# Graph aggregation with layernorm on one core: nine sections of 896 rows and one single row block in place of nine of 768, one of 1024 and two single blocks

## The diff under test

All nine sections but no wide one: HALF is 448 (7 row blocks a section), a load of 16 blocks is 56 KB a partition, and one single row block is left at the end. Six sections run in the loop; the last three and the single block have their loads written out, with a place in the ring, and the count to wait for, for each. z is turned back by three matmuls of 128 columns and two of 64 columns with 64 output partitions each. Scaled rows are written over xc, and go out in three stores: eight sections at once, section nine, the single block. u and x come in one load each. The host lays adj out to match (not shown).

```diff
-HALF = 3 * P
+HALF = 448
 CB = 2 * HALF // P
 TB = 16
 TILES = ROWS // TB
 SLOT = TB * 2 * HALF
 SLOTS = 3
-LOOPED = 9
+SECTIONS = 9
+LOOPED = 6
 TOGETHER = 3
 MAIN = LOOPED * TILES
-WIDE = 4 * P
-WIDE_TB = 4
-SINGLE_LOADS = [[24, 24, 16], [18, 14, 10, 8, 6, 4, 2, 2]]
-DIRECT = [0, 2]
-XPARTS = 4
+SECTION_LOADS = [[16, 16, 16, 16], [16, 16, 16, 16], [16, 16, 16, 8, 4, 2, 2]]
+USED = [MAIN + 4, MAIN + 8, MAIN + 15]
+EARLY = SECTIONS - 1
+SINGLE_ROW = SECTIONS * CB
+SINGLE_LOADS = [20, 16, 12, 6, 4, 2, 2, 2]
+def last_places():
+    widths = [b * 2 * HALF for loads in SECTION_LOADS for b in loads] + [b * P for b in SINGLE_LOADS]
+    taken = [(s * SLOT, (s + 1) * SLOT, MAIN - SLOTS + s + 1) for s in range(SLOTS)]
+    places = []
+    at = 0
+    for n, width in enumerate(widths):
+        if at + width > SLOTS * SLOT:
+            at = 0
+        used = max(count for first, end, count in taken if first < at + width and at < end)
+        places.append((at, width, used))
+        taken.append((at, at + width, MAIN + n + 1))
+        at += width
+    return places
+LAST = last_places()
...
-            for i in range(XPARTS):
-                part = slice(i * XB * D, (i + 1) * XB * D)
-                sp.dma_start(xd_flat[:, part], u_rows[:, part]).then_inc(x_loaded[i], 16)
-                sp.dma_start(xc_flat[:, part], x_rows[:, part]).then_inc(x_loaded[i], 16)
+            sp.dma_start(xd_flat[:, :], u_rows[:, :]).then_inc(u_loaded, 16)
+            sp.dma_start(xc_flat[:, :], x_rows[:, :]).then_inc(x_loaded, 16)
...
+            for n, (at, width, used) in enumerate(LAST):
+                sp.wait_ge(tile_used, used)
+                sp.dma_start(adj_ring[:, at:at + width],
+                             adj_last[first:first + P * width].rearrange("(p c) -> p c", p=P)
+                             ).then_inc(last_loaded[n], 16)
+                first += P * width
...
+            for k in range(HALF // P):
+                nc.tensor.matmul(z[:, k * P:(k + 1) * P], aggT[:, k * P:(k + 1) * P], ident[:, :],
+                                 start=False, stop=False)
+            for h in range(2):
+                last = nc.tensor.matmul(z[h * D:(h + 1) * D, HALF - D:HALF], aggT[:, HALF - D:HALF],
+                                        ident[:, h * D:(h + 1) * D], start=False, stop=True)
...
+            first = 0
+            for k, blocks in enumerate(SECTION_LOADS[-1]):
+                pe.wait_ge(last_loaded[n], 16)
+                if k == len(SECTION_LOADS[-1]) - 3:
+                    start_z(pe, EARLY, EARLY * CB)
+                    nc.tensor.matmul(z1[:, 0:D], ident[:, :], xc[:, SINGLE_ROW, :], start=True, stop=False)
+                multiply(pe, LAST[n][0], blocks, first)
+                first += blocks
+                n += 1
+            first = 0
+            end = sum(SINGLE_LOADS[:-1])
+            for k, blocks in enumerate(SINGLE_LOADS[:-1]):
+                pe.wait_ge(last_loaded[n], 16)
+                multiply_single(pe, LAST[n][0], blocks, first, end)
+                first += blocks
+                n += 1
+                if k == 0:
+                    turn_back(pe, EARLY)
+            pe.wait_ge(last_loaded[n], 16)
+            for b in range(SINGLE_LOADS[-1]):
+                at = LAST[n][0] + b * P
+                nc.tensor.matmul(z1[:, 0:D], adj_ring[:, at:at + P], xd[:, first + b, :], start=False, stop=False)
+            pe.wait_ge(acc1_copied, 1)
+            nc.tensor.matmul(z1[:, 0:D], aggT1[:, :], fold[:, :], start=False, stop=True).then_inc(z1_ready, 1)
...
+            act.wait_ge(z_begin, EARLY + 1)
+            act.dma_start(out_rows[:, 0:EARLY * CB * D], xc_flat[:, 0:EARLY * CB * D]).then_inc(out_stored, 16)
+            act_section(act, EARLY, USED[-1])
+            act.wait_ge(z_begin, SECTIONS + 1)
+            act.dma_start(out_rows[:, EARLY * CB * D:SINGLE_ROW * D],
+                          xc_flat[:, EARLY * CB * D:SINGLE_ROW * D]).then_inc(wide_stored, 16)
+            act.wait_ge(tile_used, USED[-1] + len(SINGLE_LOADS) - 1)
+            nc.scalar.copy(aggT1[:, :], acc1[:, 0:P]).then_inc(acc1_copied, 1)
...
+            act.dma_start(out_rows[:, SINGLE_ROW * D:ROWS * D], y1[:, :]).then_inc(last_stored, 16)
...
-            nc.vector.tensor_tensor(y[:, 0:cb], z[:, 0:cb * D].rearrange("p (b d) -> p b d", d=D),
-                                    rstd[:, 0:cb].unsqueeze(2).to_broadcast([P, cb, D]),
+            nc.vector.tensor_tensor(xc_flat[:, bass.ds(row0 * D, HALF)].rearrange("p (b d) -> p b d", d=D),
+                                    z[:, 0:HALF].rearrange("p (b d) -> p b d", d=D),
+                                    rstd[:, :].unsqueeze(2).to_broadcast([P, CB, D]),
                                     ALU.mult).then_inc(z_begin, 1)
```

More of the change, by code:

```diff
@@ L19, with build @@
 SLOTS = 3
-LOOPED = 9
+SECTIONS = 9
+LOOPED = 6
 TOGETHER = 3
 MAIN = LOOPED * TILES
-WIDE = 4 * P
-WIDE_CB = 2 * WIDE // P
-WIDE_ROW0 = LOOPED * CB
-WIDE_TB = 4
[L29 to L34, removed]
-SINGLE_LOADS = [[24, 24, 16], [18, 14, 10, 8, 6, 4, 2, 2]]
-DIRECT = [0, 2]
-LOADS = [MAIN + WIDE_TILES, MAIN + WIDE_TILES + len(SINGLE_LOADS[0])]
-XPARTS = 4
-XB = ROWS // XPARTS
+SECTION_LOADS = [[16, 16, 16, 16], [16, 16, 16, 16], [16, 16, 16, 8, 4, 2, 2]]
[3 more added lines that the diff above has]
+SINGLE_LOADS = [20, 16, 12, 6, 4, 2, 2, 2]
 P_DROP = 0.1
 EPS = 1e-5
-def build(nc, x, adj_tiles, adj_wide, adj_single, u, out):
+def last_places():
[12 more added lines that the diff above has]
+LAST = last_places()
+def build(nc, x, adj_tiles, adj_last, u, out):
     f32 = mybir.dt.float32
@@ L75, in build @@
         xd_sum = sb("xd_sum", [P, ROWS])
[L76 to L87, removed]
+        aggT = sb("aggT", [P, HALF])
+        sq = sb("sq", [P, CB, D])
+        sq_sum = sb("sq_sum", [P, CB])
+        std = sb("std", [P, CB])
+        rstd = sb("rstd", [P, CB])
+        aggT1 = sb("aggT1", [P, P])
+        sq1 = sb("sq1", [P, D])
+        sq_sum1 = sb("sq_sum1", [P, 1])
+        std1 = sb("std1", [P, 1])
+        rstd1 = sb("rstd1", [P, 1])
+        y1 = sb("y1", [P, D])
         acc = bank("acc")
         z = bank("z")
-        acc1 = [bank(f"acc1_{i}") for i in range(2)]
-        z1 = [bank(f"z1_{i}") for i in range(2)]
-        x_loaded = [sem(f"x_loaded{i}") for i in range(XPARTS)]
+        acc1 = bank("acc1")
+        z1 = bank("z1")
+        u_loaded = sem("u_loaded")
+        x_loaded = sem("x_loaded")
         adj_loaded = [sem(f"adj_loaded{i}") for i in range(SLOTS)]
-        last_loaded = [sem(f"last_loaded{i}") for i in range(PLACES)]
+        last_loaded = [sem(f"last_loaded{i}") for i in range(len(LAST))]
         tile_used = sem("tile_used")
@@ L119, in build @@
         out_stored = sem("out_stored")
+        wide_stored = sem("wide_stored")
         last_stored = sem("last_stored")
@@ L137, in _ @@
                                  adj_tiles[r * SLOTS + s]).then_inc(adj_loaded[s], 16)
[L139 to L152, removed]
-            first = 0
[L154 to L163, removed]
+            first = 0
+            for n, (at, width, used) in enumerate(LAST):
[4 more added lines that the diff above has]
+                first += P * width
         @block.gpsimd
@@ L170, in _, with multiply @@
                                     base=0, pattern=[[-1, P]], channel_multiplier=1).then_inc(ident_ready, 1)
-        def multiply(pe, at, blocks, first, width):
+        def multiply(pe, at, blocks, first):
             for b in range(blocks):
                 for h in range(2):
-                    col = at + (b * 2 + h) * width
-                    last = nc.tensor.matmul(acc[h * D:(h + 1) * D, 0:width], xd[:, first + b, :],
-                                            adj_ring[:, col:col + width],
+                    col = at + (b * 2 + h) * HALF
+                    last = nc.tensor.matmul(acc[h * D:(h + 1) * D, 0:HALF], xd[:, first + b, :],
+                                            adj_ring[:, col:col + HALF],
@@ L179, in multiply, with start_z, turn_back @@
                                             start=(first + b == 0), stop=(first + b == ROWS - 1))
             last.then_inc(tile_used, 1)
-        def start_z(pe, section, row0, width):
+        def start_z(pe, section, row0):
             pe.wait_ge(z_begin, section + 1)
-            nc.tensor.matmul(z[:, 0:width], ident[:, :], xc_flat[:, bass.ds(row0 * D, width)],
+            nc.tensor.matmul(z[:, 0:HALF], ident[:, :], xc_flat[:, bass.ds(row0 * D, HALF)],
                              start=True, stop=False)
-        def turn_back(pe, section, width):
+        def turn_back(pe, section):
@@ L189, in turn_back @@
             pe.wait_ge(acc_copied, section + 1)
-            for k in range(width // P):
-                last = nc.tensor.matmul(z[:, k * P:(k + 1) * P], aggT[:, k * P:(k + 1) * P], ident[:, :],
-                                        start=False, stop=(k == width // P - 1))
+            for k in range(HALF // P):
```

(140 more changed lines are left out.)

## The computation

```python
# x (8192, 64), adj (8192, 8192), u (8192, 64)
keep = (u >= 0.1).astype(x.dtype)
agg = jnp.matmul(adj, x * keep / 0.9)
out = layernorm(x + agg, axis=-1)     # eps 1e-5, no scale or shift
```

## The kernel as it stood

| | |
|---|---|
| time, median of 3 runs | 649.68 us (649.59 to 649.77) |
| the profiled execution's own time | 649.56 us |
| its span, first to last instruction | 647.8 us |
| TensorE matmul / weight load busy | 505.6 us (78%) / 215.9 us |
| VectorE / ScalarE busy | 39.8 us / 37.8 us |
| DMA | 274.90 MB in 11962 packets, mean 424 GB/s |
| mean granted TensorE clock | 0.939 |

### Its profile

One profiled execution on the slowest core, in us unless ns is written; L12 is line 12 of the kernel. 1 busy time (PEld: TensorE's weight loads), 2 busy tenths in 40 slices (PEclk: granted clock), 3 DMA queues, 4 the chain that ended last, 5 costly groups with the idle time before them and its releaser, 6 DMA issues.

```text
span 647.8 us, 6290 instructions
## 1 busy us (share of the span) xinstructions
PE 505.6 (78%) x2906; PEld 215.9 (33%) x2906; DVE 39.8 (6%) x48; ACT 37.8 (6%) x56; POOL 0.7 (0%) x6
## 2 busy tenths in 40 slices
PE   0286988786879788876978788797689787997796
PEld 0032333333334333332433333233234233322255
DVE  4910000000000000000000000000000000000000
ACT  0000010001001000100000010001001000100001
POOL 0000000000000000000000000000000000000000
PEclk9997989889889889989899989798989798999999
DMA  9999999999999999999999999999999999999995
GB/s 356 437 435 434 435 420 419 437 435 443 438 431 429 419 434 437 440 437 428 425 428 440 437 437 431 425 425 440 441 434 437 416 431 427 426 430 424 432 420 226
DMA packets 11962, 274.90 MB, mean 424 GB/s; under 512 B 1584, under 2 KB 2992, under 8 KB 4784
## 3 DMA queue, kind: packets, MB, share of 16 engines
q1 hardware_dynamic: 10224, 272.63, 97.9%
q10 hardware_dynamic: 1728, 2.10, 0.9%
HBM read 272.63 MB, written 2.10 MB: 424 GB/s over the span
## 4 chain that ended last, share of the span: by engine, by line
DMA 72%; PE 27%; SPq 1%; issue 0%; ACT 0%; DVE 0%
DMA adj_ring<-adj_tiles 61%; PE acc L177 25%; DMA adj_ring<-adj_wide 5%; DMA adj_ring<-adj_single 5%; PE acc L199 1%; SPq L128 0%; SPq L129 0%; PE z L185 0%; PE z L191 0%; PE z L207 0%; SPq L136 0%; SPq L131 0%; ACT sq L282 0%; ACT std L285 0%; DVE y L318 0%
## 5 line engine op out<-in xcount | busy, mean ns | idle before, releaser
L177 PE MATMUL acc<-adj_ring,xd 128*64 128x384 f32 (+1 forms) x2560 | 473.1, 530 | 135.8 <-DMA adj_ring<-adj_tiles 126.8
L177 PEld LDWEIGHTS acc<-adj_ring,xd 128*64 128x64 f32 x2560 | 189.8, 146 | 413.0 <-issue 249.7
L306 DVE TENSOR_REDUCE sq_sum<-sq 128x6 f32<-128x384 f32 (+1 forms) x10 | 5.7, 566 | 574.0 <-ACT sq L268 574.0
L266 ACT COPY aggT<-acc 128x384 f32<-128x384 f32 (+1 forms) x10 | 4.9, 490 | 420.0 <-PE acc L177 420.0
L266 ACT ACT_TABLE_LOAD x9 | 11.5, 1283 | 161.1 <-DMA out<-y 160.0
L199 PE MATMUL acc<-adj_ring,xd 128*64 128x128 f32 x248 | 15.0, 276 | 1.9 <-DMA adj_ring<-adj_single 1.9
L199 PEld LDWEIGHTS acc<-adj_ring,xd 128*64 128x64 f32 x248 | 13.3, 137 | 4.0 <-DMA adj_ring<-adj_single 3.6
L271 ACT ACT_TABLE_LOAD x9 | 11.5, 1283 | 0.2
L185 PE MATMUL z<-xc,ident 128*128 (+1 forms) x20 | 9.3, 549 | 1.2 <-DMA adj_ring<-adj_wide 1.2
L191 PEld LDWEIGHTS z<-ident,aggT 128*128 128x128 f32 x62 | 7.7, 191 | 3.3 <-ACT aggT L266 3.2
L191 PE MATMUL z<-ident,aggT 128*128 128x128 f32 x62 | 8.7, 277 | 0.0
(11 more groups left out here) (20 smaller groups left out, 8.9 us busy)
## 6 DMA issues: line engine op xcount, KB each, us to landing
adj_ring<-adj_tiles SPq DMA_DIRECT2D x36, 6144.0 KB, 32.3
adj_ring<-adj_wide SPq DMA_DIRECT2D x16, 2048.0 KB, 31.8
adj_ring<-adj_single SPq DMA_DIRECT2D x2, 1536.0 KB, 38.5
xd<-u SPq DMA_DIRECT2D x4, 512.0 KB, 7.2
xc<-x SPq DMA_DIRECT2D x4, 512.0 KB, 7.9
out<-y ACTq DMA_DIRECT2D x9, 192.0 KB, 18.5
adj_ring<-adj_single SPq DMA_DIRECT2D x1, 1152.0 KB, 34.8
adj_ring<-adj_single SPq DMA_DIRECT2D x1, 1024.0 KB, 36.8
```

The source lines that it names most:

```text
L177: last = nc.tensor.matmul(acc[h * D:(h + 1) * D, 0:width], xd[:, first + b, :], adj_ring[:, col:col + width], start=(first + b == 0), stop ...
L266: nc.scalar.copy(aggT[:, 0:width], acc[:, 0:width]).then_inc(acc_copied, 1)
L306: nc.vector.tensor_reduce(sq_sum[:, 0:cb], sq[:, 0:cb], AX.X, ALU.add).then_inc(sq_summed, 1)
```

## A guess before measuring

The stream of loads was taken to bound the kernel. A tail 7.8 us later, less a stream 1.9 us sooner, made 5.9 us slower, taken as 5.3: 655.0 us, range 650.0 to 658.5.

## Timing with the edit

Change in run time: +0.81%.

The changed kernel takes 654.25 us (median of 6 runs, 653.99 to 655.67); the kernel before took 649.46 us beside it (649.20 to 649.77). The ratio is 1.0081, 95% interval 1.0071 to 1.0091: slower by 4.8 us. The profiled execution took 655.67 us, 1.4 above the median, with a span of 653.9 us; read its rows with that in mind.

What follows compares the result with a forecast made beforehand.

Steps and rivals of the forecast that it cites:

- The loads bound the kernel: Whole kernel: queue q1 keeps the DMA engines busy 97.9% of the span; same bytes at about 431 GB/s.
- The rival: Load stream: longer packets and bundled stores lift it by 1%, 6.2 us, ending at 647.5 us; chance of faster 0.13.
- A landing is seen 2.3 us after its bytes: Section nine's third load: with this delay, TensorE starts it 24.5 us before the stream's end.
- The stream ends 1.9 us sooner: End of stream: start, store and tail terms together move it from about 640.8 to near 638.9 us.
- Two long loads for u and x instead of eight: First 20 us: 3 us were lost against 431 GB/s, of which 0.5 was expected back.
- The stores: Output stores: 5.8 us of the engines where 2.10 MB take 4.9; long rows give about 0.8 back.
- the stores that now fall behind the loads: Tail of the stream: some 0.26 MB of stores falls behind the last load, worth 0.6 us.
- The last row's squares begin 11.7 us behind the stream: Tail: z1 ends near 11.7 us behind the stream, 7.8 later than before.
- From the third load on TensorE has 36 us of work: Section nine onward: 32 blocks 24.5 us, single blocks 7.6, z's matmuls, turn-back and fold 3.4, slower stretch 0.8.
- The single blocks: TensorE's work from the third load on: 62 single blocks at 0.123 us each, 7.6 us.
- the slow stretch of TensorE's clock: TensorE's work from the third load on: half a chance of the slower stretch, 12.09 against 10.56, 0.8 us.
- the reserve: Total: 5.3 us slower taken instead of 5.9, as some of the lag may be hidden.

## Afterwards

### Why the prediction was right

The main cause of the 4.8 us is the size of the last long load. The changed kernel brings section nine's third load in as 16 blocks, 7.3 MB. TensorE idles 4.44 us for it, receives it whole 24 us before the stream of loads ends, and then has 37 us of work without a wait, the first part of it at half clock after that gap. So the last row's squares begin 13.1 us behind the stream instead of 4.8 (the end of each stream is the bytes left at 630 us, taken at 431 GB/s). With section nine's second load cut into pieces of 8 blocks and its third and fourth into pieces of 4, nothing else changed, the kernel took 647.99 us instead of 654.25: all of the loss is gone and 0.2% beside it (ratio to the kernel before 0.9979, 0.9970 to 0.9988). With only the third and fourth cut it took 648.57, and its trace against that of the change shows two parts of the loss: about 4.4 us are TensorE's wait for the whole load, and about 2.5 the second fall of its clock.

The prediction was 655.0 us (650.0 to 658.5), slower; 654.25 was measured. By its steps:

- *The loads bound the kernel, and the same bytes at the same rate leave only start, stores and tail.* Right: 432 GB/s between 20 and 620 us in both traces. The rival, longer packets that lift the stream by 1%, did not come. The Trainium skill's page "DMA: Bandwidth & Descriptors", section "Where 436 GB/s comes from", gives 435 GB/s as the ceiling of the way into on-chip memory; the 432 measured agree with a stream that already stood there. That section of the Trainium skill also warns that for transfers between HBM and on-chip memory about 358 GB/s of the HBM side bind; with one core running, the 432 measured here decide against that.
- *A landing is seen 2.3 us after its bytes, so the third load lands 24.5 us before the stream's end.* It landed 24.0 us before it, which by the prediction's 26.7 us of bytes makes the delay 2.7, so the step held within half a microsecond. The same page of the Trainium skill, in section "Anatomy of one DMA", gives about 2.0 us as the fixed cost of a DMA, most of it the confirmation that the last byte is written, for DMAs issued from GpSimd; these are issued from SyncE, and no run here takes the cost apart.
- *The stream ends 1.9 us sooner.* Right: about 2.3 us, 637.6 against 639.9. Two long loads for u and x instead of eight were to give 0.5; the first 20 us moved 0.52 MB more, 1.2 us. Putting the eight loads back took 0.85 us more by the medians, with overlapping intervals, and 0.8 by the window. The stores were to give 0.8; their share fell from 0.9 to 0.8%, about 0.6, but a tenth of a per cent is as fine as that share is given. With 0.6 for the stores that now fall behind the loads that makes 2.4. These terms are not resolved further, as one unit of GB/s in the middle is already 1.4 us.
- *The last row's squares begin 11.7 us behind the stream, where they began 3.9 behind it before.* They begin 13.1 behind. The 3.9 came from a stream's end of 640.8 that was reckoned from the bytes after 640 us alone; reckoned as above it is 4.8. So the lag grew by 8.3 us, where 7.8 was forecast.
- *From the third load on TensorE has 36 us of work.* It was 37.1, where the terms add up to 36.3. The 32 blocks were put at 0.77 us each; a 16-block load at full clock took 12.27, the same. The single blocks took 6.8 for 7.6, z and its turning back 3.1 for 3.4. The mis-sized term is the slow stretch of TensorE's clock, entered at 0.8 us: 21.06 us for 96 instructions, against 18.3 for 96 where no clock was lost, make 2.8. That size was on view: 0.8 is half of 12.09 less 10.56, but the chain before also has a row 2.6 us longer than 10.56 for the same 64 instructions:

```profile
308.32 13.19 PE acc L177 x64
```

  These are windows of the change (us, busy us of PE, PEld, DVE, ACT and POOL, granted clock, DMA share, GB/s):

```profile
609.00:613.60 4.60, 0.17 (x2) 0.00 (x0) 0.00 (x0) 0.00 (x0) 0.00 (x0) 0.88 0.97 418
613.60:616.00 2.40, 2.39 (x8) 0.85 (x10) 0.00 (x0) 0.00 (x0) 0.00 (x0) 0.50 0.94 406
616.00:619.00 3.00, 3.00 (x12) 0.94 (x10) 0.00 (x0) 0.00 (x0) 0.00 (x0) 0.50 1.02 431
619.00:624.00 5.00, 5.00 (x30) 1.83 (x28) 0.00 (x0) 0.00 (x0) 0.00 (x0) 0.97 0.94 400
```

  TensorE idled ahead of the load. The granted clock fell to 0.50 (1.2 GHz) in that gap, and the 0.97 of the last window puts its rise near 619.3 us. With the first store moved ahead the same 96 took 19.79, with the eight loads back 19.60: the stretch varies between traces of the same load. The profiled execution of the change, 1.4 us above the median, has the longest of the three; that this is what sets it apart is argued, not shown, as its other executions left no trace.
- *0.6 us held back for a lag that might be hidden.* Nothing was hidden. The extra 8.3 us of lag less the 2.3 of the stream make 6.0, the two profiled executions differ by 6.1, and the sum before the reserve was 5.9. Between the medians it is 4.8, and the reserve brought the forecast to 5.3. So the mechanism was right, but that the number is as close as 0.75 us is partly luck: the reserve stood for something that did not happen, and in the sum a slow stretch 2.0 us longer than entered and a landing 0.5 later were offset by the single blocks and z (1.1 us less), the larger lag of before (0.9) and the earlier end of the stream (0.4).

Other causes were tried. Issuing the 1.38 MB store of six sections earlier left 653.87 us, where 651 had been expected if the late store held up the loads. And that the 448-column matmuls are too slow in themselves is ruled out by the split loads, which run the same matmuls and are 6.3 us faster. Halving only the third load gave 649.22 us, cutting it and the 8-block load behind it into four-block loads 648.57. The first of those was 1.3 us better than forecast and the second 1.6 worse: with four-block loads the second load, still whole, had become what TensorE worked off from 595.21 us to the end.

What stays: with all of it split the squares begin 5.3 us behind the stream (643.16, with 3.40 MB left at 630 us), close to the 4.8 of before. The chain is then on TensorE from the single row's 20-block load at 634.19. Other sizes for the single row's loads weren't tried.

### What to carry to other kernels

Where a stream of loads sets the time, the last long load sets the tail. Add up what the consumer still has to do from the moment that this load lands, and compare it with what the stream still has to bring; here 37 us stood against 24, though TensorE was the faster of the two in every load. Start to make the loads smaller where the work that is left no longer fits into what the stream still brings. Here that was at the last section's second load and not only in its last quarter: from 595.10 us on, 48 blocks at 0.77 us and the 9.9 us of the single row and z behind them, an estimate of 47 us from the rows, stood against 42.5 us of stream. Then look at the chain again, since the next whole load upstream takes over.

### What the runs showed of the hardware that was not expected

- The first 20 us move 367 GB/s with u and x in eight 512 KB loads ahead of 48 KB-a-partition loads, 376 with the eight loads ahead of 56 KB ones, 393 with two 2 MB loads. The first of these steps has no explanation here.
- The slow stretch after an idle gap cost 1.3 to 2.8 us for the same load in three traces: 96 instructions took 19.60 us with u and x in eight loads, 19.79 with a store moved ahead and 21.06 in the change, against 18.3 at full clock. In the trace before, rows of 64 that take 10.56 at their shortest stand at 12.09 and at 13.19. The Trainium skill's page "TensorE: Matmul & The Clock Gate", section "What's actually happening", says that the clock knows two levels, half and full, and falls in idleness; the windows agree, 0.50 after the gap and 1.00 from 630 to 640 us.
